# Head output transposes of 27 units through VectorE block turns and DRAM in a gated-slot attention kernel

## What was changed

`FAR` is 26. For units 0 to 26 VectorE writes the gated head output in a layout of 32-column blocks, norms it and turns all of it in blocks of 32 by 32 in one instruction. SyncE's queue stores it to a DRAM tensor in four transfers and loads it transposed into `oT_lo` in four more; ScalarE copies the high part from there and VectorE subtracts in place. Their output product comes one unit later (in unit u that of u-2); unit 28 makes the product of unit 26 whole at its start. Units 27 to 31 keep the TensorE transposes. The block tiles of keys and decay move from `o` to `wT` and `p`, the turn of the keys stands behind `wT`, the order of the SyncE queue is another, and the loops of all engines are written out.

```diff
+FAR = UNITS - B - 2
...
-    e_blocks = o[:, 0, :, :].rearrange("p c d -> p (c d)")
-    k_blocks = o[:, 1, :, :].rearrange("p c d -> p (c d)")[:, 0:(CH - 1) * P]
+    o_flat = o[:, :, :, :].rearrange("p a c d -> p (a c d)")
+    o_far = o_flat.rearrange("p (b a c d) -> p b a c d", b=BL, a=2, d=BK)
+    e_blocks, k_blocks = wT[:, :], p[:, 0:(CH - 1) * P]
+    o_dram = nc.dram_tensor("o_transposed", (BK, BL, 2 * T), F32, kind="Internal").ap()
...
+    def splits_wait(u):
+
+        return CH * (u if u > FAR + 1 else u - 1)
+
+    def product_of(u):
+
+        if u > FAR + 1:
+            return u - 1
+        return u - 2 if u > 1 else None
+
+    def o_free(eng, u):
+
+        if u and u - 1 <= FAR:
+            eng.wait_ge(s_ost, 16 * BL * u)
+        elif u:
+            eng.wait_ge(s_tro, 2 * (u - 1 - FAR))
+
+    def pair_of_next(u):
+
+        return (u + B - 1) // B
 
     def job_bank(j, i):
 
...
+        def store_o(v):
+
+            sp.wait_ge(s_ob, v + 1)
+            for i in range(BL):
+                sp.dma_start(o_dram.rearrange("v b (n i t) -> i v (b n) t", i=BL, t=BK)[i],
+                             o_flat[BK * i:BK * (i + 1), :].rearrange("v (n t) -> v n t", t=BK)).then_inc(s_ost, 16)
+
+        def load_oT(v):
+
+            sp.wait_ge(s_ost, 16 * BL * (v + 1))
+            if v:
+                sp.wait_ge(s_y, CH * v)
+            for b in range(BL):
+                sp.dma_start(ol[BK * b:BK * (b + 1), :, :].rearrange("v a t -> v (a t)").bitcast(F32), o_dram[:, b, :]
+                             ).then_inc(s_old, 16)
+
...
-            if isinstance(nu, int) and nu == 1:
-                sp.wait_ge(s_hvd, nu)
+            sp.wait_ge(s_hvd, nu)
...
+            sp.wait_ge(s_kst, 16 * BL * nu)
...
-        with sp.Fori(0, PAIRS - 1) as h:
-            for i in range(1, B + 1):
-                u = h * B + i
-                load_q8(u)
-                if i == 1:
-                    load_skq(h + 1, 0)
-                    load_vg(h + 1)
-                store_e(u + 1)
-                load_e(u + 1)
-                if i == 2:
-                    load_skq(h + 1, 1)
-                store_k(u + 1)
-                if i == 2:
-                    load_skq(h + 1, 2)
-                    load_o(h + 1, 0)
-                if i == B:
-                    load_o(h + 1, 1)
-                load_k(u + 1)
-                store_q8(h * B + i)
+        for u in range(1, UNITS - B + 1):
+            i, pair = (u - 1) % B + 1, (u + B - 1) // B
+            load_q8(u)
+            if u - 1 <= FAR:
+                store_o(u - 1)
+            if i == 2:
+                load_skq(pair, 1)
+            store_e(u + 1)
+            load_e(u + 1)
+            if i == 1:
+                load_vg(pair)
+            if u - 1 <= FAR:
+                load_oT(u - 1)
+            store_k(u + 1)
+            if i == 2:
+                load_skq(pair, 2)
+            if i == 3:
+                load_o(pair, 0)
+            if u == UNITS - B or (i == 1 and u > 1):
+                load_o(u // B, 1)
+            load_k(u + 1)
+            if i == 1:
+                load_skq(pair, 0)
+            store_q8(u)
...
+        def whole_product(v):
+
+            pe.wait_ge(s_bm, 2 * (v + 2))
+            pe.wait_ge(s_oev, 2 * (v + 2))
+            pe.wait_ge(s_oh, 2 * (v + 1))
+            pe.wait_ge(s_ol, 2 * (v + 1))
+            out_product(v, range(CH))
+
...
+            if u == FAR + 2:
+                whole_product(FAR)
+                pe.wait_ge(s_ya, CH * FAR + 2)
...
-            if not first:
+            if u > FAR + 1:
                 pe.wait_ge(s_bm, 2 * u)
                 if tail and i >= 2:
                     pe.wait_ge(s_nl, CH * (i - 1))
+                if u == FAR + 2:
+                    pe.wait_ge(s_ya, CH * (FAR + 1))
                 out_transposes(u - 1, A)
...
-                pe.wait_ge(s_oh, 2 * u)
-                pe.wait_ge(s_ol, 2 * u)
-                if i % B == 1:
-                    pe.wait_ge(s_wl, 5 * pair_of(u, i) + 5)
-                out_product(u - 1, (0, 1))
+            v = product_of(u)
+            if v is not None:
+                pe.wait_ge(s_oh, 2 * (v + 1))
+                pe.wait_ge(s_ol, 2 * (v + 1))
+                if v % B == 0:
+                    pe.wait_ge(s_wl, 5 * (v // B) + 5)
+                out_product(v, (0, 1))
 
             pe.wait_ge(s_oks, u + 1)
             for c in range(CH):
                 mm = pe.transpose(T0[:, c * P:(c + 1) * P], p[:, c * P:(c + 1) * P], ident[:, :])
             mm.then_inc(s_trs, 1)
-            if not first:
-                out_product(u - 1, (2, 3))
+            if v is not None:
+                out_product(v, (2, 3))
             if not last:
                 job(QT, nu, ni)
 
...
-            if not first:
-                pe.wait_ge(s_ya, u * CH)
+            if v is not None:
+                pe.wait_ge(s_ya, CH * (v + 1))
...
+        def far_hi(v):
+
+            act.wait_ge(s_old, 16 * BL * (v + 1))
+            for a in range(2):
+                copy(oh[:, a, :], ol[:, a, :].bitcast(F32)).then_inc(s_oh, 1)
+
...
-                act.wait_ge(s_tro, 2 * u)
-            if not a and not last:
-                act.wait_ge(s_est, 16 * BL * (u + 1))
+            if not a and u <= FAR:
+                act.wait_ge(s_am, 2 * u + 4)
+            elif not a:
+                o_free(act, u)
             for c in range(CH):
                 head = O[a][:, c * P:(c + 1) * P]
-                act.activation(head if a else o[:, a, c, :], head, ACT.Square,
+                unused = head if a else T0[:, c * P:(c + 1) * P] if u <= FAR else o[:, a, c, :]
+                act.activation(unused, head, ACT.Square,
                                accum_out=ssq[:, 2 * c + a:2 * c + a + 1]).then_inc(s_sq, 1)
 
         def unit(u, i, last=False, tail=False):
...
-            if not first:
+            if u > FAR + 1:
                 out_hi(u - 1, A)
+            elif u > 1:
+                far_hi(u - 2)
             if i == 3 and not tail:
...
-            if not (isinstance(nu, int) and nu == 1):
-                dve.wait_ge(s_tro, 2 * (nu - 1))
+            dve.wait_ge(s_hkd, nu)
             dve.transpose(e_blocks.rearrange("p (b c m) -> p b c m", b=BL, m=BK),
                           eT[ni % 2][:, :].rearrange("p (c b t) -> p b c t", c=CH, t=BK)).then_inc(s_eb, 1)
 
         def k_turn(nu):
 
             dve.wait_ge(s_k, nu + 1)
+            dve.wait_ge(s_trw, nu)
             dve.transpose(k_blocks.rearrange("p (b c m) -> p b c m", b=BL, m=BK),
                           kT[:, 0:(CH - 1) * P].rearrange("p (c b t) -> p b c t", c=CH - 1, t=BK)
                           ).then_inc(s_kb, 1)
 
+        def o_turn(v):
+
+            dve.wait_ge(s_og, 2 * (v + 1))
+            dve.transpose(o_flat, o_flat).then_inc(s_ob, 1)
+
...
-                if not (isinstance(u, int) and u == 0):
-                    dve.wait_ge(s_tro, 2 * u)
+                o_free(dve, u)
             else:
                 dve.wait_ge(s_sq, 8 * u + CH)
+            if u <= FAR:
+                dve.tensor_tensor(o_far[:, :, a, :, :], O[a][:, :].rearrange("p (c b d) -> p b c d", c=CH, d=BK),
+                                  g[i % 2][:, :, a, :].rearrange("p c (b d) -> p b c d", d=BK),
+                                  ALU.mult).then_inc(s_oev, 1)
...
+                if u <= FAR:
+                    scale = rstd[:, :].rearrange("p (s c a) -> p s c a", s=1, a=2)[:, :, :, a:a + 1]
+                    dve.tensor_tensor(o_far[:, :, a, :, :], o_far[:, :, a, :, :],
+                                      scale.broadcast_to([P, BL, CH, BK]), ALU.mult).then_inc(s_og, 1)
+                    continue
...
+        def far_lo(v):
+            for a in range(2):
+                dve.wait_ge(s_oh, 2 * v + a + 1)
+                lo(ol[:, a, :], ol[:, a, :].bitcast(F32), oh[:, a, :]).then_inc(s_ol, 1)
...
+            if u and u - 1 <= FAR:
+                o_turn(u - 1)
+            if u == FAR + 2:
+                for c in range(CH):
+                    add_y(FAR, c)
...
-            if not first:
+            if u > FAR + 1:
                 out_lo(u - 1, A)
+            elif u > 1:
+                far_lo(u - 2)
             if not last:
...
+                dve.wait_ge(s_kst, 16 * BL * u)
...
-
-            if not last:
-                k_turn(nu)
+            elif v is not None:
+                add_y(v, 0)
+                add_y(v, 1)
+
             p3, ok3 = (s[:, :].rearrange("p (s m) -> p s m", m=M) for s in (p, T0))
             dve.wait_ge(s_trs, u + 1)
             dve.tensor_reduce(mx[:, :], ok3, AX.X, ALU.max).then_inc(s_max, 1)
...
-                dve.wait_ge(s_kst, 16 * BL * (u + 1))
+                dve.wait_ge(s_est, 16 * BL * (u + 1))
             dve.tensor_tensor(wT[:, :], T1[:, :], cT[i % 2][:, :], ALU.mult).then_inc(s_wT, 1)
+            if not last:
+                k_turn(nu)
...
+            if u == FAR + 1:
+                far_lo(FAR)
...
```

(128 more changed lines are left out.)

## What the kernel has to compute

```python
x = hidden_states                       # (4, 512, 512) float32
n = layernorm(x)
q, k, s = heads(n @ Wq, 64), heads(n @ Wk, 64), clip(heads(n @ Ws, 64), -32, 32)   # 16 heads
v, g = heads(n @ Wv, 128), n @ Wg
z = cumlogsumexp(s, over time); gate_t = exp(z[t-1] - z[t]); p_t = exp(s_t - z_t)
hk = hk * gate_t + k_t outer p_t;   ok_t = q_t * 64**-0.5 @ hk        # scan over t
pv = softmax(ok)
hv = hv * gate_t + p_t outer v_t;   o_t = pv_t @ hv                   # scan over t
o = o * rsqrt(mean(o**2) + 1e-5) * g_norm_weight * (g * sigmoid(g))
x = x + o.reshape(b, t, 2048) @ Wo
h = layernorm(x)                        # then a SwiGLU, 1536 wide, with float8-rounded weights
x = x + ((silu(h @ Wg8 * sg) * (h @ Wu8 * su)) @ Wd8) * sd
```

## The kernel as it stood

| | |
|---|---|
| time, median of 3 | 1408.71 us (1408.02 to 1409.19) |
| profiled execution, its own time | 1409.4 us |
| its span | 1407.3 us |
| TensorE busy (PE) | 1381.2 us, 98% |
| VectorE busy (DVE) | 1002.6 us, 71% |
| ScalarE busy (ACT) | 402.4 us, 29% |
| GpSimd busy (POOL) | 142.7 us, 10% |
| TensorE's share of the chain that ended last | 90% |
| mean granted TensorE clock | 0.998 |
| DMA packets, bytes | 190142, 85.50 MB |

### Profiler output for the unedited kernel

One profiled execution on the slowest core, in us unless ns is written; L12 is line 12 of the kernel. 1 busy time (PEld: TensorE's weight loads), 2 busy tenths in 40 slices (PEclk: granted clock), 3 DMA queues, 4 the chain that ended last, 5 costly groups with the idle time before them and its releaser, 6 DMA issues.

```text
span 1407.3 us, 23398 instructions
## 1 busy us (share of the span) xinstructions
PE 1381.2 (98%) x8263; PEld 1141.0 (81%) x8263; DVE 1002.6 (71%) x1623; ACT 402.4 (29%) x1181; POOL 142.7 (10%) x106
## 2 busy tenths in 40 slices
PE   6899999999999999999999999999999999999998
PEld 5788888888888888888888888888888878888886
DVE  8777877787778777777787777777777875545454
ACT  4222332233222322332223232323232323222221
POOL 3001110111011101110111010102010010000000
PEclk9999999999999999999999999999999999999999
DMA  5132123212321232122213221312131430000000
GB/s 179 44 83 68 46 53 83 68 46 53 91 69 46 56 80 76 46 65 71 68 45 88 50 69 47 94 45 70 45 88 25 133 120 1 31 1 30 0 30 31
DMA packets 190142, 85.50 MB, mean 61 GB/s; under 512 B 126448, under 2 KB 177264, under 8 KB 190064
## 3 DMA queue, kind: packets, MB, share of 16 engines
q1 hardware_dynamic: 190064, 84.34, 22.5%
HBM read 56.44 MB, written 27.85 MB: 60 GB/s over the span
## 4 chain that ended last, share of the span: by engine, by line
PE 90%; DMA 3%; DVE 3%; SPq 2%; issue 1%; ACT 1%; POOL 0%; DVEq 0%; ACTq 0%
PE bank L398 17%; PE bank L400 17%; PE bank L399 16%; PE bank L116 12%; PE bank L1468 6%; PE bank L590 4%; PE bank L523 3%; PE bank L573 3%; PE bank L467 2%; PE bank L459 2%; PE bank L510 2%; PE bank L578 2%; DMA stage<-in_L_attn_Wk 1%; PE bank L539 1%; DMA e_tokens<-o 1%
## 5 line engine op out<-in xcount | busy, mean ns | idle before, releaser
L398 PE MATMUL bank<-wvg_hi,xT_hi 128*128 128x512 f32 x512 | 208.9, 408 | 0.6 <-POOL wvg_lo L851 0.6
L400 PE MATMUL bank<-wvg_hi,xT_lo 128*128 128x512 f32 x512 | 200.2, 391 | 0.0
L399 PE MATMUL bank<-wvg_lo,xT_hi 128*128 128x512 f32 x512 | 199.8, 390 | 0.0
L651 ACT ACTIVATE a_and_v<-bank 128x256 f32<-128x256 f32 x128 | 49.0, 383 | 285.9 <-PE bank L400 285.8
L1026 DVE TENSOR_TENSOR y<-y,bank 128x512 f32<-128x512 f32 x128 | 87.4, 684 | 41.4 <-PE bank L400 37.3
L398 PEld LDWEIGHTS bank<-wvg_hi,xT_hi 128*128 128x128 f32 x512 | 96.3, 188 | 22.5 <-issue 1.8
L400 PEld LDWEIGHTS bank<-wvg_hi,xT_lo 128*128 128x128 f32 x512 | 96.1, 188 | 21.0
L399 PEld LDWEIGHTS bank<-wvg_lo,xT_hi 128*128 128x128 f32 x512 | 96.5, 188 | 17.2
L880 POOL TENSOR_TENSOR rstd<-ssq,neg_half 128x8 f32<-128x8 f32 x32 | 52.4, 1637 | 557.2 <-DVE ssq L982 557.2
L930 DVE RECIPROCAL cT<-cT 128x512 f32<-128x512 f32 x32 | 107.3, 3353 | 1.1
L398 PE MATMUL bank<-wo_hi,oT_hi 128*128 128x512 f32 x256 | 106.3, 415 | 0.0
(11 more groups left out here) (157 smaller groups left out, 3063.4 us busy)
## 6 DMA issues: line engine op xcount, KB each, us to landing
fp_weights<-q SPq DMA_DIRECT2D x28, 318.0 KB, 2.7
e_tokens<-o SPq DMA_DIRECT2D x124, 64.0 KB, 2.2
e_tok<-e_tokens SPq DMA_DIRECT2D x124, 64.0 KB, 2.0
k_tokens<-o SPq DMA_DIRECT2D x124, 48.0 KB, 2.1
k_tok_then_wT<-k_tokens SPq DMA_DIRECT2D x124, 48.0 KB, 1.9
stage_vg<-in_L_attn_Wv SPq DMA_DIRECT2D x32, 128.0 KB, 2.7
stage_vg<-in_L_attn_Wg SPq DMA_DIRECT2D x32, 128.0 KB, 3.3
stage<-in_L_attn_Wo SPq DMA_DIRECT2D x16, 256.0 KB, 2.6
```

Of the source, the lines that this page charges most:

```text
L398: pe.matmul(dst, w_hi, m_hi, start=(k == 0), stop=False)
L399: pe.matmul(dst, w_hi, m_lo, start=False, stop=False)
L400: last = pe.matmul(dst, w_lo, m_hi, start=False, stop=(k == n - 1))
L651: return act.activation(dst, src, ACT.Copy)
```

## Measured

New time over old: 0.9832, so faster.

| | before | after |
|---|---|---|
| time, median | 1408.37 us (1407.76 to 1409.19) | 1384.55 us (1384.24 to 1384.99) |
| after / before, 95% interval | | 0.9832 (0.9820 to 0.9844) |
| span of the profiled execution | 1407.3 us | 1382.6 us |
| TensorE busy | 1381.2 us | 1357.9 us |
| VectorE busy | 1002.6 us | 1046.3 us |

What follows compares the result with a forecast made beforehand. The prediction took TensorE, busy for 98% of the span, as the bound. Its terms summed as 1408.7 - 23 + 4.5 = 1390 us; it forecast 1389 us, range 1383 to 1399.

Steps and rivals of the forecast that it cites:

- The main cause: TensorE, 27 units: eight transposes leave its path, 0.85 us each unit, 23 us in all if nothing new is waited for.
- The new VectorE turn: VectorE ahead of clip, hk and hv: at most 1.4 us per unit, leaving about 0.4 of 2.6 us slack.
- The waits in seven units: Units where VectorE also subtracts two wvg parts, 1.15 us each: TensorE waits about 0.5 us, 3 to 4 in all.
- The late product: Unit 28, output product made whole there: may cost another 1 us.
- Writing the loops out: Loops written out: should change nothing, since the engines that had them are not the bound.
- The queue of SyncE: SyncE's queue, eight more transfers per unit: counted as nothing, since its data is wanted much later.
- The other side: hv or reloaded key tile 1.5 us late in all 27 units: 40 us waiting, about 1426 us; slower 0.06.

## Review

### Why the prediction was right, and which terms were mis-sized

**The main cause.** The kernel became faster because eight TensorE transposes per unit left the engine that is the bound. The prediction said that 27 x 0.85 us = 23 us would go from TensorE's path. The trace gives 0.87 us per unit, a distance from unit to unit (the pitch) of 33.39 us where it was 34.26, in all 23.5 us. With eight transposes of unused data put back on TensorE and everything else as changed, the kernel took 1403.61 us against 1384.55. That is 19.1 us and not 23.5, because the added cover also took away 4.3 us of waits, the seven that are told of below.

**The new VectorE turn.** The prediction said at most 1.4 us, and that it would leave 0.4 us of slack at the hv step. The turn of 128x1024 takes 1.25 us, and 1.8 us of slack are left. The step that was wrong is adding the turn in full to the chain: before, VectorE waited 0.77 us for TensorE's state product ahead of its hv copy, and 0.23 us of that wait are left. The copy starts 1.74 us behind the start of that product in both kernels, so the turn cost the slack nothing, and what went from 2.6 to 1.8 us is the 0.85 us of the transposes.

**The waits in seven units.** The prediction said that the turn and two wvg subtractions of 1.15 us would make TensorE wait about 0.5 us in seven units, 3 to 4 us in all. The waits came, 0.61 us each, 4.3 us in all, and the size is in part luck. The loss of cover, the 0.85 us of transposes in which VectorE used to catch up, was rightly in the account: with them back on TensorE the waits were gone. But the price of the two subtractions was wrong, and at the price that was taken there would have been no wait. With the two at the 2.35 us they took before, the scaling of ok would have ended at 680.75 + 2.35 + 0.7 = 683.8 us and TensorE wants it only at about 684.2. In the changed kernel GpSimd's own two subtractions of the same weights start 0.16 us ahead of VectorE's, and VectorE's take 3.37 us. With VectorE's two moved ahead of the decay turn, the same work in the same stretch, they took 2.37 us, and the kernel took 1380.20 us; with them moved behind the scaling it took 1380.01 us. The Trainium skill, "SBUF — State Buffer", section "Who interferes with whom", says that a VectorE instruction with two SBUF inputs contends with a GpSimd instruction that reads SBUF, and that issue order decides who blocks. The traces agree. When VectorE started first, its first subtraction took 0.65 us and its second 1.78, and when GpSimd started first they took 1.67 and 1.78. GpSimd's first took 1.53 us as the second to start and 1.27 as the first.

**The late product.** For making the output product of unit 26 whole in unit 28 the prediction said 1 us, and the distances from unit to unit give 1.1 us. Of it 0.79 us lie in unit 1, which is left without an output product, so that TensorE waits there for the scaled ok.

**What the sum left out.** The prediction had no term for the new orders of the loads, the splits and the block turns, and this is the main reason why the time came out 4.4 us lower than forecast (its own terms added up to 1390 us, the forecast was 1389). With the transposes back on TensorE the kernel was still 4.5 us faster than the kernel before. (1) ScalarE's split of the second projection weight stood ahead of the exponential and waited for its load; the change puts it behind. In the traces that is 2.8 us over seven units. The kernel before, with only this order of the second and third weight and the first Wo load, took 1406.17 us against 1408.14, 2.0 us less. (2) In unit 0 TensorE waited 2.4 us for wT, and VectorE had waited 3.6 us for the store of the key blocks before it could write that tile:

```profile
62.70 0.69 DVE L1133 TENSOR_TENSOR k_tok_then_wT<-bank,cT 128x512 f32<-128x512 f32 x1 [3.60 <-DMA k_tokens<-o]
...
63.45 2.08 PE L573 MATMUL bank<-k_tok_then_wT,eT 64*128 64x128 f32 x16 [2.42 <-DVE k_tok_then_wT L1133]
```

In the changed kernel the store of the keys no longer stands ahead of wT, and the wait is gone:

```profile
59.19 0.68 DVE L1226 TENSOR_TENSOR k_tok_then_wT<-bank,cT 128x512 f32<-128x512 f32 x1
```

(3) Directly behind that wait the granted clock was at half for 3.4 us, worth 1.6 us in the profiled execution. That the wait of (2) goes by the moved key turn is read from the traces and was not run by itself. Writing the loops out changed nothing that is clear of the noise (1407.66 against 1408.14 us; at most 2.4 us by the interval), as predicted.

**The queue of SyncE.** The prediction counted nothing for eight more transfers a unit. This is borne out: with the transposes back on TensorE and the transfers still there, the distance from unit to unit was 34.26 us as before, though packets rose from 190142 to 307670.

**The other side.** For the kernel to be slower, the turn or the reloaded keys had to be late by 1.5 us in every unit. TensorE waited for neither in any unit of the steady stretch.

### What to carry to other kernels

When one engine is busy for 98% of the span and hardly waits, the start-to-start time of what leaves it is the gain, and what a second engine takes over is first paid from the idle time that stands ahead of its own waits. Look at what two engines do at the same instant: an order that lets GpSimd start 0.16 us first cost VectorE 1 us and, once the cover of the transposes was gone, TensorE 0.61. Orders that look free should be priced too: one wait in unit 0 and the lower clock behind it were worth 4.0 us in the traces, as much as the transposes of four to five units.

### What was not expected of the hardware

**Two engines on the same operands' side.** VectorE's wvg subtraction, two SBUF inputs, has a median of 682 ns before, 1669 ns in the changed kernel and 683 to 688 ns in the two kernels that changed its place, with the same shape and the same data. The median hides that in the kernel before one of each pair was slow as well: 0.65 us for the one that started ahead of GpSimd and 1.78 for the next, against 1.67 and 1.78 in the changed kernel. Its GpSimd counterpart takes 2.98 to 3.24 us a pair beside it (1.27 + 1.75 when it starts first, 1.53 + 1.75 when VectorE does), and 2.53 us in the variant where VectorE's pair comes later.

**The clock behind a short wait.** Before, TensorE was idle for 2.42 us in unit 0 and then ran at a granted clock of 0.50, the 1.2 GHz level, for 3.4 us. The windows of before, where the third number from the end is the granted clock:

```profile
58.00:60.90 2.90, 2.90 (x15) 2.16 (x13) 1.07 (x3) 1.70 (x3) 1.09 (x1) 1.00 0.46 114
60.90:63.40 2.50, 0.13 (x1) 0.00 (x0) 0.70 (x2) 0.66 (x2) 0.19 (x1) 0.97 0.58 112
63.40:66.60 3.20, 3.15 (x29) 3.16 (x31) 2.88 (x5) 1.35 (x2) 0.96 (x1) 0.50 0.07 26
66.60:70.00 3.40, 3.40 (x28) 2.88 (x27) 2.52 (x4) 0.00 (x0) 0.31 (x1) 0.99 0.24 58
```

Sixteen small products that take 1.16 us in other units took 2.08 there, and from their start to that of the third group of small products behind the wait 66.59 - 63.45 = 3.14 us passed in place of 1.67, which accounts for 1.5 of the 1.6 us. The traces of the two variants of the kernel before, with a wait of 2.5 and 2.1 us at that place, have the same stretch; the changed kernel and its variants, where the wait is gone, have none. Whether every execution of the kernel before has it stays open.
